# Two-layer relational graph attention: layer 1's k lookups on TensorE, 48 steps three to a tile instead of 30 steps one to two units

### Which function is being tuned?

```python
def rgat_conv(x, W, q, k, b, src, dst, etype, heads, out_ch, n_nodes):
    xr = jnp.einsum('nd,rdf->rnf', x, W)
    oi = xr[etype, dst]
    oj = xr[etype, src]
    qi = oi @ q
    kj = oj @ k
    alpha = jax.nn.leaky_relu(qi + kj, NEG_SLOPE)
    m = jax.ops.segment_max(alpha, dst, num_segments=n_nodes)
    e = jnp.exp(alpha - m[dst])
    z = jax.ops.segment_sum(e, dst, num_segments=n_nodes)
    a = e / (z[dst] + EPS)
    msg = (a[:, :, None] * oj.reshape(-1, heads, out_ch)).reshape(-1, heads * out_ch)
    return jax.ops.segment_sum(msg, dst, num_segments=n_nodes) + b

h = jax.nn.elu(rgat_conv(x, W1, q1, k1, b1, ...))
out = rgat_conv(h, W2, q2, k2, b2, ...)
return _layernorm(x + out)
```

### What does the change do?

In layer 1 the looked-up tiles become 7 to 22 (pairs 1 to 8), still three steps to each, so 48 steps are looked up and 392 gathered, in place of 30 and 410. The product of a step is split into three of 100 columns, one for each relation, whose answers for the three steps of a tile lie side by side in banks 6 and 7; VectorE is signalled once a tile, behind the fourth unit, and takes the three steps then. The gathers' waits come in bursts of 18 for each tile's 6 units (8 units of lead) in place of every second gather; in layer 2 the bursts of 16 stay and lie two units later. The carries of q are turned within the fourth tile, behind its third and fourth unit, and the places are loaded one pair of tiles earlier.

```diff
-    LOOKED = [range(3, 8), range(0, 8)]
+    LOOKED = [range(1, 9), range(0, 8)]
     PER = [3, 6]
-    BEFORE = [0, FOUND[0]]
+    BEFORE = [0, GROUPS[0]]
+    LOOK_UNITS = [[1, 2, 3], [0, 1, 2, 3, 4, 5]]
-    PACE = 2
-    BURST = 16
+    BURST = [18, 16]
+    LEAD = [8, 1]
 
     def units_before(l, n):
-        if l == 0:
-            return 5 * n // 16 - 1 if n % PACE == 0 else 0
-        return UNITS * n // BURST - 1 if n % BURST == 0 else 0
+        return LEAD[l] + UNITS * n // BURST[l] if n and n % BURST[l] == 0 else 0
...
+        def found_places(m):
+
+            area = lambda b, at, n: bank[b][:, at * NT * HM:(at + n) * NT * HM].rearrange("p (r t h) -> p r t h", r=n, h=HM)
+            if m < 2:
+                return [(0, area(6 + m, 0, R))]
+            return [(0, area(6, R, 2)), (2, area(7, R, 1))]
...
                 def look_up(i, k, m):
 
-                    q = PER[0] * (2 * (i - LOOKED[0][0]) + k) + m
-                    b = 6 + (PER[0] * k + m) % 2
-                    pe.wait_ge(s["places_hot"], 2 * (i - LOOKED[0][0]) + k + 1)
-                    pe.wait_ge(s["k_taken"], q + 1)
-                    pe.matmul(bank[b][:, 0:KCOLS * H], place_hots[:, k, m, :], qk_node[0:TN, :, R * H:2 * R * H],
-                              start=True, stop=True).then_inc(s["looked"], 1)
+                    g = 2 * (i - LOOKED[l][0]) + k
                     if m == 0:
+                        pe.wait_ge(s["places_hot"], BEFORE[l] + g + 1)
+                        pe.wait_ge(s["k_taken"], BEFORE[l] + g + (1 if l == 1 else 2))
+                    if l == 1:
+                        last = pe.matmul(bank[6 + k][:, m * KCOLS:(m + 1) * KCOLS], place_hots[:, k, m, :],
+                                         qk_node[0:TN, :, R:2 * R], start=True, stop=True)
+                    else:
+                        for first, places in found_places(m):
+                            for r in range(places.shape[1]):
+                                at = (R + first + r) * H
+                                last = pe.matmul(places[:, r, :, :], place_hots[:, k, m, :], qk_node[0:TN, :, at:at + H],
+                                                 start=True, stop=True)
+                    if m == PER[l] - 1:
                         last.then_inc(s["looked"], 1)
...
-                    meets_q = {0: {2: turn_rows}} if l == 0 else {1: {5: turn_q_ends}, 2: {0: turn_q_carry}}
-                    dense(k, k, meets_q.get(k, ()), k)
-                if l == 0:
-                    turn_q_ends()
-                    turn_q_carry()
+                    if l == 0:
+                        meets = {0: {2: turn_rows}, 3: {2: turn_q_ends, 3: turn_q_carry}}
+                    else:
+                        meets = {1: {5: turn_q_ends}, 2: {0: turn_q_carry}}
+                    dense(k, k, meets.get(k, ()), k)
...
-                middle = LOOKED[0][0] + 1 if l == 0 else 2
+                middle = 3 - l
...
+                def select(g):
+
+                    dve.wait_ge(s["looked"], g + 1)
+                    for m in range(PER[0]):
+                        q = PER[0] * g + m
+                        kept = picked[:, m % 2, 0:KCOLS * H]
+                        if m == 0:
+                            dve.wait_ge(s["k_found"], g)
+                        kept_4 = kept.rearrange("p (r t h) -> p r t h", r=R, h=H)
+                        numbers = iota_n[:, 0:KCOLS].rearrange("p (r t) -> p r t", r=R).unsqueeze(3).to_broadcast([P, R, NT, H])
+                        for first, places in found_places(m):
+                            some = slice(first, first + places.shape[1])
+                            taken = nc.vector.scalar_tensor_tensor(out=kept_4[:, some], in0=numbers[:, some], scalar=sel[:, q:q + 1],
+                                                                   in1=places, op0=ALU.is_equal, op1=ALU.mult)
...
```

More of the change, by code:

```diff
@@ L83, in rgat_kernel @@
     FOUND = [n * g for n, g in zip(PER, GROUPS)]
-    BEFORE = [0, FOUND[0]]
+    BEFORE = [0, GROUPS[0]]
+    LOOK_UNITS = [[1, 2, 3], [0, 1, 2, 3, 4, 5]]
     KCOLS = NT * R
-    PACE = 2
-    BURST = 16
+    BURST = [18, 16]
+    LEAD = [8, 1]
     def units_before(l, n):
-        if l == 0:
-            return 5 * n // 16 - 1 if n % PACE == 0 else 0
-        return UNITS * n // BURST - 1 if n % BURST == 0 else 0
-    assert all(units_before(l, n) <= UNITS * (NT - 3) for l in range(2) for n in range(STEPS - FOUND[l]))
-    assert max(FOUND) <= ROWS and KCOLS * HM <= 512 and KCOLS * PER[1] <= 512 and PER[1] == UNITS
+        return LEAD[l] + UNITS * n // BURST[l] if n and n % BURST[l] == 0 else 0
+    assert all(units_before(l, n) <= UNITS * (NT - 2) for l in range(2) for n in range(STEPS - FOUND[l]))
+    assert max(FOUND) <= ROWS and KCOLS * PER[1] <= 512 and PER[1] == UNITS
+    assert KCOLS * HM + 2 * NT * HM <= 512 and PER[0] == R == 3
     assert HEADS[1] == 1 and HEADS[0] == HM and UNITS % DBANKS == 0 and UNITS == 2 * R
@@ L200, in looking_room @@
         def looking_room(l):
-            ends = ends_of([FOUND[l] * P // 2, 2 * PER[l] * P, 2 * KCOLS * max(HEADS[l], PER[l] * l), 6 * FOUND[l]])
+            ends = ends_of([FOUND[l] * P // 2, 2 * PER[l] * P, 2 * KCOLS * (PER[1] if l else HM), 6 * FOUND[l]])
             assert ends[-1] <= RL * R * HM * (l + 1)
@@ L706, in look_up @@
                 def look_up(i, k, m):
-                    q = PER[0] * (2 * (i - LOOKED[0][0]) + k) + m
-                    b = 6 + (PER[0] * k + m) % 2
-                    pe.wait_ge(s["places_hot"], 2 * (i - LOOKED[0][0]) + k + 1)
-                    pe.wait_ge(s["k_taken"], q + 1)
-                    pe.matmul(bank[b][:, 0:KCOLS * H], place_hots[:, k, m, :], qk_node[0:TN, :, R * H:2 * R * H],
-                              start=True, stop=True).then_inc(s["looked"], 1)
-                def look_up_in_tile(i, k, m):
-                    g = 2 * (i - LOOKED[1][0]) + k
-                    if m == 0:
[L719 to L723, removed]
+                    g = 2 * (i - LOOKED[l][0]) + k
+                    if m == 0:
+                        pe.wait_ge(s["places_hot"], BEFORE[l] + g + 1)
[10 more added lines that the diff above has]
+                    if m == PER[l] - 1:
                         last.then_inc(s["looked"], 1)
@@ L728, in looking_pair @@
                         pe.wait_ge(s["drow_loaded"][k], 16 * (l * PAIRS + i + 1))
-                        step = UNITS // PER[l]
-                        look = look_up if l == 0 else look_up_in_tile
-                        dense(U + 2 * i + k, k, {step * (m + 1) - 1: lambda m=m: look(i, k, m) for m in range(PER[l])})
+                        dense(U + 2 * i + k, k, {u: lambda m=m: look_up(i, k, m) for m, u in enumerate(LOOK_UNITS[l])})
                 def turn_q_ends():
@@ L744, in _ @@
                 for k in range(U):
-                    meets_q = {0: {2: turn_rows}} if l == 0 else {1: {5: turn_q_ends}, 2: {0: turn_q_carry}}
-                    dense(k, k, meets_q.get(k, ()), k)
-                if l == 0:
-                    turn_q_ends()
-                    turn_q_carry()
+                    if l == 0:
[3 more added lines that the diff above has]
+                    dense(k, k, meets.get(k, ()), k)
                 pe.wait_ge(s["qcarry_taken"], l + 1)
-                if l == 0:
-                    with pe.Fori(0, LOOKED[0][0]) as i:
-                        dense_pair(i)
+                for i in range(LOOKED[l][0]):
+                    dense_pair(i)
                 pe.wait_ge(s["qk_copied"], 2 + W0 + NT)
-                with pe.Fori(LOOKED[l][0], PAIRS - 2) as i:
+                with pe.Fori(LOOKED[l][0], LOOKED[l][-1] + 1) as i:
                     looking_pair(i)
@@ L764, in turn_k @@
                     if c == 0:
-                        pe.wait_ge(s["k_found"], FOUND[0] + GROUPS[1] * l)
+                        pe.wait_ge(s["k_found"], BEFORE[l] + GROUPS[l])
                     k_lanes = k_edge[:, 0:STEPS * H].rearrange("p (c r h) -> p c h r", c=RC, h=H)
@@ L803, in _ @@
                 pe.sem_inc(s["step_done"], GS)
-                for i in range(PAIRS - 2, PAIRS):
+                for i in range(LOOKED[l][-1] + 1, PAIRS):
                     dense_pair(i, dict(zip(spots, meets)))
@@ L1218, in _ @@
                 if l == 0:
-                    pool.wait_ge(s["k_found"], FOUND[0])
+                    pool.wait_ge(s["k_found"], GROUPS[0])
                     nc.gpsimd.memset(big[0:TN, 0:ALPHA_AT], 0.0).then_inc(s["sums_zeroed"], 1)
@@ L1436, in _ @@
                 place_of(sel[:, found], sel_t[:, found], sel_y[:, found], sel_i[:, found], sel_n[:, found], sel_p[:, found])
-                link(nc.vector.tensor_tensor(sel_t[:, found], sel_t[:, found], sel_p[:, found], ALU.subtract))
-                link(nc.vector.scalar_tensor_tensor(out=sel[:, found], in0=sel_t[:, found], scalar=float(R), in1=sel_n[:, found],
```

(22 more changed lines are left out.)

### What did one profiled run look like?

One profiled execution on the slowest core, in us unless ns is written; L12 is line 12 of the kernel. 1 busy time (PEld: TensorE's weight loads), 2 busy tenths in 40 slices (PEclk: granted clock), 3 DMA queues, 4 the chain that ended last, 5 costly groups with the idle time before them and its releaser, 6 DMA issues.

```text
span 2618.6 us, 44341 instructions
## 1 busy us (share of the span) xinstructions
PE 2552.5 (97%) x10643; PEld 1782.2 (68%) x10643; DVE 1066.0 (41%) x2094; ACT 1114.1 (43%) x3115; POOL 1656.4 (63%) x1723
## 2 busy tenths in 40 slices
PE   8999999999989999999979999999998999999998
PEld 8855555555579999999966556666654555555554
DVE  6722302222378888888883101101002233322332
ACT  1111111111169999999964111111111566656664
POOL 1077777777657777777735766666621677767775
PEclk8899999999989999999999999999999999999999
DMA  7642333323269999989833332222222999999997
GB/s 256 198 100 71 81 98 85 85 73 85 72 212 316 313 319 311 321 309 324 302 128 94 89 119 65 60 64 65 59 65 87 321 318 320 324 326 330 329 337 251
DMA packets 160322, 503.13 MB, mean 192 GB/s; under 512 B 56787, under 2 KB 57084, under 8 KB 159871
## 3 DMA queue, kind: packets, MB, share of 16 engines
q0 software_dynamic: 97392, 354.51, 41.0%
q1 hardware_dynamic: 54449, 143.18, 17.0%
q10 hardware_dynamic: 8396, 4.34, 0.6%
HBM read 422.31 MB, written 79.53 MB: 192 GB/s over the span
## 4 chain that ended last, share of the span: by engine, by line
PE 93%; DMA 3%; DVE 1%; issue 1%; POOL 1%; ACT 1%; ACTq 0%; DVEq 0%; SPq 0%; POOLq 0%
PE banks L691 44%; PE banks L825 22%; PE banks L848 10%; PE banks L844 10%; PE banks L539 2%; DMA ring<-xr_table,row_idx 2%; PE banks L549 2%; PE banks L592 1%; PE banks L721 1%; POOL ring L1236 1%; PE banks L712 1%; PE banks L532 0%; DMA big<-in_W_turned 0%; ACT ring L896 0%; DMA qkw<-in_L_gnn_k 0%
## 5 line engine op out<-in xcount | busy, mean ns | idle before, releaser
L691 PE MATMUL banks<-work 128*125 128x384 f32 x3600 | 1188.1, 487 | 0.6 <-DVEq L1415 0.6
L1236 POOL DMA_INDIRECT ring<-xr_table,row_idx x880 | 835.3, 949 | 368.6 <-PE banks L848 146.1
L691 PEld LDWEIGHTS banks<-work 128*125 128x125 f32 x3600 | 666.7, 188 | 452.0 <-issue 1.7
L1213 POOL DMA_INDIRECT big<-k_table,row_idx x754 | 729.9, 968 | 310.4 <-issue 219.9
L987 ACT COPY ring<-banks 125x384 f32<-125x384 f32 x300 | 143.8, 480 | 1060.5 <-PE banks L691 1048.4
L825 PE MATMUL banks<-ring,work 128*125 128x193 f32 x3520 | 580.3, 327 | 5.4 <-ACT work L1018 5.4
L825 PEld LDWEIGHTS banks<-ring,work 128*125 128x125 f32 x3520 | 580.0, 188 | 5.7 <-issue 5.7
L1018 ACT ACTIVATE work<-work,wE 128x125 f32<-128x125 f32 x1760 | 548.5, 388 | 37.4 <-DVE work L1582 26.3
L1597 DVE TENSOR_TENSOR big<-big,banks 125x772 f32 x440 | 421.7, 958 | 71.1 <-PE banks L825 52.9
L844 PE MATMUL banks<-ring,work 128*125 128x384 f32 x880 | 359.6, 491 | 15.9 <-DMA ring<-xr_table,row_idx 15.8
L848 PE MATMUL banks<-ring,work 128*125 128x386 f32 x880 | 360.3, 491 | 0.0
(11 more groups left out here) (242 smaller groups left out, 1017.1 us busy)
## 6 DMA issues: line engine op xcount, KB each, us to landing
xr_table<-ring SPq DMA_DIRECT2D x75, 337.8 KB
xr_table<-ring SPq DMA_DIRECT2D x75, 336.9 KB
ring<-xr_table,row_idx POOLq DMA_INDIRECT x880, 5.3
work<-in_L_gnn_W SPq DMA_DIRECT2D x36, 384.0 KB, 6.4
big<-k_table,row_idx POOLq DMA_INDIRECT x754, 2.4
work<-in_x_turned SPq DMA_DIRECT2D x25, 375.0 KB, 4.4
out<-work SPq DMA_DIRECT2D x25, 336.0 KB
big<-in_x_turned SPq DMA_DIRECT2D x20, 375.0 KB, 4.0
```

What stands on the lines that cost most here:

```text
L691: last = pe.matmul(bank[b][0:TN, 0:n_cols], xT_slot(k, TN)[:, c, :], w_cols(r, first, n_cols)[:, c, :], start=(c == 0), stop=(c == DC - 1))
L1213: nc.gpsimd.indirect_dma_start(k_at(l, st), None, ktab[l], bass.IndirectOffsetOnAxis(ap=row_idx[:, st:st + 1], axis=0)).then_inc(s["k_gath ...
L1236: nc.gpsimd.indirect_dma_start(ring[:, st % GS, 0:ROWW[l]], None, xrtab[l], bass.IndirectOffsetOnAxis(ap=row_idx[:, st:st + 1], axis=0)).t ...
```

### How long did it take before?

| | |
|---|---|
| time, median of 3 (lowest, highest) | 2621.62 us (2620.83, 2623.45) |
| the profiled execution: its time, its span | 2620.23 us, 2618.6 us |
| granted TensorE clock over the span | 0.986 |
| busy: TensorE, VectorE, ScalarE, GpSimd | 97%, 41%, 43%, 63% |
| chain that ended last: TensorE, DMA, VectorE | 93%, 3%, 1% |
| dense products (L691), both layers | 1188.1 us busy |
| k gathers of GpSimd (L1213), both layers | 754 gathers, mean 968 ns each |

### Did it help?

Run time stayed within half a per cent, up by 0.38%.

The changed kernel takes 2633.21 us (median of 33 executions, 2627.49 to 2640.71), the kernel before 2623.57 us beside it (33 executions, 2614.51 to 2634.45). The ratio is 1.0038, 95% interval 1.0029 to 1.0047: slower by 7.6 to 12.3 us. The profiled execution has a span of 2631.2 us.

A forecast was written before the change was run, and what follows sets the result against it. The prediction took TensorE's own work in layer 1's dense stage as the bound: 29.8 - 15.3 - 1.4 = 13.1 us slower, giving 2634.5 us, slower by 0.5%, between 2628 and 2640; chance of slower 0.88.

The forecast's parts named there:

- the gap at q's carries: Layer 1's dense stage, between 251.83 and 253.66 us: turning q's carries earlier was estimated to remove 1.4 us.
- neither the gathers nor the signals count: Layer 1's dense stage: 18 gathers fewer, one signal for three, and bursts were said to shorten nothing that sets the end.
- the price of a step: Layer 1's lookups on TensorE: six instructions at 100 ns, about 0.62 us with the refill, 29.8 us for 48.
- The strongest way to the other side: Lookups at 0.51 us and some 8 us gained where stages meet, leaving about 2621 us; no separate chance given.
- the 13.1 forecast: Layer 1's dense stage: 29.8 us added, 15.3 and 1.4 us removed, so 13.1 us slower; bounds +7.8 and +18.

### Why was the prediction right, and what it missed?

The forecast was 2634.5 us and slower by 0.5%; measured were 2633.21 us and slower by 0.38% (0.29% to 0.47%).

**The main cause: TensorE, which was the limit of this stage, got 15.2 us more work.** With the change the stretch from the first dense product of layer 1 to the first turn of k took 579.5 us, before 564.3 us. The kernel before paid 30 x 0.51 = 15.3 us for its lookups; the changed one pays 48 x 0.67 = 32.2 us, and 1.6 us went with the gap at q's carries: 32.2 - 15.3 - 1.6 = 15.3. Each part was seen alone. With 30 steps in the new form the stretch was 567.5 us, so 18 more steps are 12.0 us. With 48 steps as whole products it was 571.8 us, so the split is 7.7 us. With the carries moved alone it was 562.7 us.

**Right, for this stage: neither the gathers nor the signals count.** The prediction gave nothing to 18 gathers fewer, the bursts and one signal a tile, because TensorE had no gaps. The kernel with 30 steps in the new form kept bursts, early places and single signals, and the one with 48 whole products had the 18 gathers fewer; the stretch of each is explained by the lookups and the carries alone to 0.2 us. Layer 2's dense stage, whose bursts moved, did not gain either to speak of: from its first transposes to its first edge product it took 686.9 us before and 686.3 after.

**Mis-sized: the price of a step.** The prediction took 100 ns for a short instruction, 0.62 us a step and 29.8 us for the 48, from two-instruction lookups of 75 columns (0.20 us) and from transposes of 128 columns (0.44 us for four). It was 0.65 us and 0.02 in the unit behind, 32.2 us: 0.67 / 6 = 112 ns for an instruction of 100 columns, where the rate of the 300 columns, 0.51 us for two, gives 85 ns. The 75 columns misled because only their own 0.20 us was read. In the trace of the kernel before the unit behind them takes 3.90 us in place of 3.87:

```profile
1530.88 3.90 PE banks L691 x12
1534.78 0.20 PE banks L721 x2
```

From one such lookup to the next it is 4.093 us (65.49 us for sixteen), 0.223 more than the unit's 3.87, and so 112 ns for each of the two, as for 100 columns. The transposes' 110 ns is no sign of a floor: the columns' rate alone gives 0.85 x 128 = 109 ns. So a product of 75 columns cost as much as one of 100. That each instruction's own load of weights is this price is the likely reading, but no run separates it from another fixed cost of an instruction. The Trainium skill, "TensorE: Matmul & The Clock Gate", section "LDWEIGHTS (loading the stationary operand)", gives a load's time as its columns over 1.2 in ns, so 107 ns for 128 columns (an estimate from that page). The 112 ns are near it; the records of the loads themselves last 190 ns each and overlap the instruction ahead, so this trace doesn't show the load's share.

**Missed: some 5 us of the 15 don't show in the times, and a loss of the kernel before is the best reading.** By the interval of the result 3 to 8 us are missing. The strongest way to the other side was said to be some 8 us gained as GpSimd's gathers and clears end earlier. The direction was near, the mechanism another: a collision of GpSimd's clear (its memset of 12288 columns behind the last gather of k) with VectorE's small write (a tensor_scalar of 12 columns ahead of the sums that the turns of k feed). In the kernel before the dense units hardly held the gathers (4.9 us in all), and the clear started in one execution 2.2 us behind the small write, in another 0.34 us ahead of it. In that one the write took 10.05 us in place of 0.17, until the clear's end, TensorE stood 6.24 us at the second turn of k, and the next turn and unit ran for the most part at a granted clock of 0.50, the 1.2 GHz level: 1.11 and 6.39 us where they take 0.44 and 3.87. Together 6.24 + 0.67 + 2.52 = 9.4 us, all of the difference between 58.7 and 49.3 us from the first turn of k to the edge stage. In the changed kernel the bursts tie the clear to the dense tiles: the last one held GpSimd 2.5 us in both of its traces, and GpSimd was free for the clear 568.6 us behind the first dense product in both. The clear then started 8.5 us ahead of the write, which lost 1.95 us, and the turns of k lost nothing. The Trainium skill, "SBUF — State Buffer", section "Who interferes with whom", says that a tensor_scalar of VectorE in a two-port mode and a GpSimd instruction exclude one another and the later one blocks fully. This trace agrees, with an end 0.03 us behind the clear's, though no run shows in which mode the write ran; and in the other execution VectorE's two-input sums took their usual 0.69 us during the clear.

What is shown is this collision and its 9.4 us. How often the kernel before meets it is not: of its two traces one has it, and in a third, with the clear held back behind the write, GpSimd was ready 0.34 us ahead of the write, so that it would have met it too. From the missing 5 us and 9.4 us for each one would need about half of the executions, an estimate. Three measurements go the way of this reading. With the clear held back in both kernels they stood 13.5 us apart by their medians, against 9.6 without. The kernel with the carries moved alone, whose trace has no collision, was 0.23% faster than before (0.04% to 0.43%), more than the 1.6 us of its stretch; the changed kernel stands 0.61%, 16 us, above it by the two ratios, and their stretches differ by 16.8. And the median time less the stretch is 2056 to 2061 us for the kernel before in its four measurements and for the changed kernel with 30 steps, whose clear started 1.0 us behind the write, but 2051 to 2055 us for the five other kernels; in four of these the clear starts 7.5 us or more ahead of the write or is held behind it. That grouping was made after the measurements.

None of this settles it. The kernel before gained only 0.11% from holding the clear back, with an interval (-0.27% to +0.06%) that includes nothing, and the unchanged kernel measured once more differed from itself by 0.15%, nearly as much as is missing. Another place is left untested: the dense stretch began at 129.7 to 137.6 us in the four traces with the dense code of before or its carries alone moved, and at 128.7 to 131.8 us in the four with 48 steps or the new form, so that part of the 5 us may lie ahead of it.

**In part luck: the nearness of the number.** The forecast lies 1.3 us from the measured time, but the steps were priced 2.4 us too low and some 5 us of the stage's loss didn't show in the times, and the forecast stood on 2621.6 us of 3 executions, where the kernel before took 2623.57 us in 33. The stage alone, 15.2 us, was 2.1 us more than the 13.1 forecast; the time, 9.6 us, was 3.5 less.

### What carries over to other kernels?

When an engine has no gaps in the chain of waits, price its new instructions first: here 18 transfers fewer, fewer signals and other waits on other engines bought nothing in that stage. Price a short instruction from one start to the next of the same kind, with what the unit behind it pays, and not by its own row: the 75 columns read as 100 ns and cost 112. Splitting one float32 product into three brought six instructions where there were two, each at 112 ns for 100 columns, so 48 whole products would have cost 7.7 us less; with 0.85 ns a column in the long ones, an instruction stops getting cheaper below about 130 columns (112 / 0.85, an estimate). Where a stage's trace says more than the times do, look in a second execution of the kernel before for a loss that comes and goes, and measure how far the unchanged kernel differs from itself.

### What did the runs show of the hardware that was not expected?

- A VectorE tensor_scalar of 128 x 12 took 10.05 us when a GpSimd memset of 125 x 12288 (10.36 us) had started 0.34 us ahead of it; it took 2.85 us (48 whole products) and 1.95 us (the changed kernel) when it came late in the memset, and 0.17 us beside none. In all three it ended 0.03 or 0.04 us behind the memset.
- A short float32 instruction on TensorE cost 112 ns with 75 columns and with 100, where one of 300 took 255 ns.
- TensorE stood 6.24 us, up to 704.73 us. In the window that holds most of the stand and the work right behind it the granted clock was 0.53, the 1.2 GHz level for most of it; it was full ahead of it and nearly so in the window behind:

```profile
690.00:700.00 10.00, 8.48 (x29) 1.00 0.14 44
700.00:710.00 10.00, 5.27 (x11) 0.53 0.11 33
710.00:720.00 10.00, 10.00 (x36) 0.96 0.13 39
```

(Kernel before, second execution; columns: window, us, TensorE busy us and instructions, granted clock, DMA share, GB/s.)

- The dense stretch repeats to 0.1 us between executions, while the first product of that stage began anywhere from 128.7 to 137.6 us in eight traces whose code up to there is the same. The traces show where it moves: of seven groups of 24 products in the short first stage, each took either 5.22 us or 2.8 to 3.1 us. The latest trace has no short group, the four earliest have three each. The granted clock doesn't tell them apart (it reads 1.00 from 30 to 80 us in the latest, 0.55 to 0.92 in one of the earliest), and what decides it wasn't tried.
